# The second mixture's last chunk worked on by every expert, and padding that fetches distinct rows

### Which function is being tuned?

```python
def ffn(h, router_w, gate_up_proj, down_proj, ...):        # 4096 tokens, H = 256, E = 64 experts, I = 64, TOP_K = 8
    shared = silu(h @ shared_gate_w.T) * (h @ shared_up_w.T) @ shared_down_w.T
    shared = sigmoid(h @ shared_expert_gate_w.T) * shared
    top_vals, top_idx = top_k(softmax(h @ router_w.T), TOP_K)
    top_vals = top_vals / sum(top_vals, axis=-1, keepdims=True)
    comb = zeros((T, E)).at[arange(T)[:, None], top_idx].add(top_vals)
    def body(acc, (wgu, wd, w_e)):                          # once for each expert
        g, u = split(h @ wgu.T, 2, axis=-1)
        return acc + (silu(g) * u) @ wd.T * w_e[:, None]
    return scan(body, 0, (gate_up_proj, down_proj, comb.T)) + shared

x = x + 0.5 * ffn(layernorm(x))        # first mixture
x = x + attention(layernorm(x))        # linear attention, 16 heads
x = x + 0.5 * ffn(layernorm(x))        # second mixture, same weights
```

### Which lines change?

The second mixture lists only 7 of its 8 chunks: 224 columns of places, 288 tiles, 72 blocks. For the last chunk's 512 tokens, all 64 experts are computed in 32 pairs, each token's result weighted by `comb` (zero where the expert was not chosen); the pairs are issued among the gathers of results, six gathered rows to a pair. For that the weights are laid out in pairs, and four more DMAs bring the odd experts' down weights to partitions 64 to 127. The ring of gathered rows in the second mixture has 16 places and not 32. In both mixtures, places without a token fetch row 32p on partition p. Core of the diff:

```diff
+    CHUNKS = (NCH, NCH - 1)
+    SLOTS_OF = tuple(c * TT * TOPK for c in CHUNKS)
+    NB_OF = tuple((s + E) // BLK for s in SLOTS_OF)
+    PAIRS = E // 2
-    YR = 32
+    YR = (32, 16)
...
@@ sync: after the weights' reload
             for i in range(2):
                 load_d(i, w_reloaded)
+            at_even = wd[I:P, :].rearrange("p (k u h two c) -> p k u h two c", k=KH, h=2, two=2, c=I)
+            odd = down[:, :].rearrange("p (k u h two c) -> p k u h two c", k=KH, h=2, two=2, c=I)
+            for k in range(KH):
+                for h in range(2):
+                    sp.dma_start(at_even[:, k, :, h, 0, :], odd[:, k, :, h, 1, :]).then_inc(odd_loaded, 16)
             store_xn(2 * NCH - 1)
+            sp.wait_ge(comb_ready, 1)
+            sp.dma_start(comb_dram, expo.rearrange("p j n -> p (j n)")).then_inc(comb_stored, 16)
             experts(1)
+            for par in range(2):
+                sp.wait_ge(y_stored[par], 16 * (NB_OF[0] + NB_OF[1]) // 2)
+            c = NCH - 1
+            sp.dma_start(dx, xn_dram[c * CH:(c + 1) * CH, :].rearrange("(j p) h -> p j h", p=P)).then_inc(d_loaded, 16)
+            sp.dma_start(d_comb.rearrange("p j n -> p (j n)"), comb_dram).then_inc(d_loaded, 16)
...
@@ vector: idx in positions (pad_row holds 32p - 2048)
+                nc.vector.tensor_scalar(step_s, step_d, 0.0, pad_row[:, 0:1], ALU.is_equal, ALU.mult
+                                        ).then_inc(idx_step, 1)
...
@@ vector
+            def last_chunk():
+                rows = 0
+                for u in range(PAIRS):
+                    combine(1, rows, min(rows + 6, SLOTS_OF[1]))
+                    rows = min(rows + 6, SLOTS_OF[1])
+                    par = u % 2
+                    act = d_act[par]
+                    dve.wait_ge(d_th_ready, u + 1)
+                    if u >= 2:
+                        dve.wait_ge(d_down, u - 1)
+                    nc.vector.scalar_tensor_tensor(out=act, in0=d_th, scalar=1.0, in1=dg_ps[par][:, :],
+                                                   op0=ALU.add, op1=ALU.mult).then_inc(d_step, 1)
+                    dve.wait_ge(d_step, 2 * u + 1)
+                    nc.vector.tensor_tensor(act, act, du_ps[par][:, :], ALU.mult).then_inc(d_step, 1)
+                    dve.wait_ge(d_step, 2 * u + 2)
+                    nc.vector.tensor_tensor(act, act, dw_ps[par][:, :], ALU.mult).then_inc(d_act_ready, 1)
...
+                combine(1, rows, SLOTS_OF[1])
...
@@ tensor
+                def pair(u):
+                    par = u % 2
...
+                    if u >= 2:
+                        pe.wait_ge(d_act_ready, u - 1)
+                    for ps, c0 in ((dg_ps[par], 0), (du_ps[par], P)):
+                        for k in range(KH):
+                            nc.tensor.matmul(ps[:, :], wgu[:, k * E * P + u * 2 * P + c0:k * E * P + u * 2 * P + c0 + P],
+                                             dT[:, k, :], start=(k == 0), stop=(k == KH - 1))
+                    for a in range(2):
+                        i = nc.tensor.matmul(dw_ps[par][a * I:(a + 1) * I, :],
+                                             ident[0:E, 2 * u + a:2 * u + a + 1].broadcast_to([E, I]),
+                                             combT[0:E, :], start=True, stop=True)
+                    i.then_inc(pair_in_psum, 1)
+
+                def pair_down(u):
+                    pe.wait_ge(d_act_ready, u + 1)
+                    for j in range(TT):
+                        i = nc.tensor.matmul(dy_ps[j // 2][:, (j % 2) * H:(j % 2 + 1) * H],
+                                             d_act[u % 2][:, j * P:(j + 1) * P],
+                                             wd4[:, :, 4 * u:4 * u + 4:2, :],
+                                             start=False, stop=(u == PAIRS - 1 and j % 2 == 1))
+                    i.then_inc(d_down, 1)
...
+                for u in range(PAIRS):
+                    if u + 1 < PAIRS:
+                        pair(u + 1)
+                    pair_down(u)
```

More of the change, by code:

```diff
@@ L132, in macaron_kernel @@
         step_d = part(NT)
+        step_g = part(NT)
         hi_half = part(SLOTS)
@@ L146, in macaron_kernel @@
         ys = [part(BLK * H) for _ in range(2)]
+        at[0] = 0
+        yb1 = [part(H) for _ in range(YR[1])]
+        dT = part(KH * CH).rearrange("p (k n) -> p k n", k=KH)
+        combT = part(CH)
+        d_comb = part(TT * E).rearrange("p (j n) -> p j n", j=TT)
+        at_free = at[0]
+        dx = part(TT * H).rearrange("p (j n) -> p j n", j=TT)
+        at[0] = at_free
+        d_th = part(CH)
+        d_act = [part(CH) for _ in range(2)]
         def lent(region):
@@ L157, in macaron_kernel @@
         of_wd, of_wgu = lent(wd), lent(wgu)
-        yb = [of_wd(H) for _ in range(YR)]
+        yb0 = [of_wd(H) for _ in range(YR[0])]
+        yb = (yb0, yb1)
         u_gate = [of_wd(KH * CH).rearrange("p (k n) -> p k n", k=KH) for _ in range(2)]
@@ L266, in macaron_kernel @@
         y_stored = [sem(f"y_stored{i}") for i in range(2)]
-        yb_loaded = [sem(f"yb_loaded{i}") for i in range(YR)]
+        yb_loaded = [sem(f"yb_loaded{i}") for i in range(YR[0])]
         combined = sem("combined")
         out_stored = sem("out_stored")
+        comb_step = sem("comb_step")
+        comb_ready = sem("comb_ready")
+        comb_stored = sem("comb_stored")
+        odd_loaded = sem("odd_loaded")
+        d_loaded = sem("d_loaded")
+        dT_in_psum = sem("dT_in_psum")
+        combT_in_psum = sem("combT_in_psum")
+        dT_ready = sem("dT_ready")
+        combT_ready = sem("combT_ready")
+        pair_in_psum = sem("pair_in_psum")
+        d_th_ready = sem("d_th_ready")
+        d_step = sem("d_step")
+        d_act_ready = sem("d_act_ready")
+        d_down = sem("d_down")
+        d_added = sem("d_added")
         a_bn = sem("a_bn")
@@ L362, in experts @@
                     sp.wait_ge(combined, SLOTS)
-                with sp.Fori(0, NB // 2) as q:
+                with sp.Fori(0, NB_OF[f] // 2) as q:
                     for par in range(2):
@@ L390, in _, with store_out @@
                 load_d(i, w_reloaded)
+            at_even = wd[I:P, :].rearrange("p (k u h two c) -> p k u h two c", k=KH, h=2, two=2, c=I)
[3 more added lines that the diff above has]
+                    sp.dma_start(at_even[:, k, :, h, 0, :], odd[:, k, :, h, 1, :]).then_inc(odd_loaded, 16)
             store_xn(2 * NCH - 1)
+            sp.wait_ge(comb_ready, 1)
+            sp.dma_start(comb_dram, expo.rearrange("p j n -> p (j n)")).then_inc(comb_stored, 16)
             experts(1)
-            for c in range(NCH):
-                sp.wait_ge(combined, SLOTS + (c + 1) * TT * TOPK)
+            for par in range(2):
+                sp.wait_ge(y_stored[par], 16 * (NB_OF[0] + NB_OF[1]) // 2)
+            for i in range(2):
+                sp.wait_ge(xn_stored[i], 16 * NCH)
+            sp.wait_ge(comb_stored, 16)
+            c = NCH - 1
+            sp.dma_start(dx, xn_dram[c * CH:(c + 1) * CH, :].rearrange("(j p) h -> p j h", p=P)).then_inc(d_loaded, 16)
+            sp.dma_start(d_comb.rearrange("p j n -> p (j n)"), comb_dram).then_inc(d_loaded, 16)
+            def store_out(c):
                 sp.dma_start(out[c, :, :, :].rearrange("p j h -> p (j h)"),
                              tiles(c).rearrange("p j h -> p (j h)")).then_inc(out_stored, 16)
+            for c in range(CHUNKS[1]):
+                sp.wait_ge(combined, SLOTS + (c + 1) * FULL)
+                if c == CHUNKS[1] - 1:
+                    sp.wait_ge(d_added, 2)
+                    store_out(NCH - 1)
+                store_out(c)
             sp.wait_ge(out_stored, 16 * NCH)
@@ L450, in experts @@
                     pool.wait_ge(xn_stored[i], 16 * (NCH // 2) * (f + 1))
-                for t in range(NT):
+                for t in range(NB_OF[f] * BLK):
                     if t >= RING:
@@ L460, in combine @@
                 for par in range(2):
[L461 to L465, removed]
+                    pool.wait_ge(y_stored[par], 16 * sum(NB_OF[0:f + 1]) // 2)
+                ring = YR[f]
+                for i in range(SLOTS_OF[f]):
+                    c, k, j = i // FULL, i // TT % TOPK, i % TT
+                    if i >= ring:
+                        pool.wait_ge(combined, f * SLOTS + i - ring + 1)
                     at_col = (c * TT + j) * TOPK + k
                     nc.gpsimd.indirect_dma_start(
-                        out=yb[i % YR], out_offset=None, in_=y_dram,
+                        out=yb[f][i % ring], out_offset=None, in_=y_dram,
                         in_offset=bass.IndirectOffsetOnAxis(ap=pos_u[:, at_col:at_col + 1], axis=0)
-                        ).then_inc(yb_loaded[i % YR], 16)
+                        ).then_inc(yb_loaded[i % ring], 16)
             prepare()
@@ L533, in positions @@
                 act_e.wait_ge(half_ready, f + 1)
-                act_e.wait_ge(consts16, 4)
-                for i in range(SLOTS):
+                act_e.wait_ge(consts16, 6)
```

(144 more changed lines are left out.)

36 lines of the change are left out of this document (19 added, 17 removed).

### What did one profiled run look like?

How to read it: one execution, slowest core, us unless ns; L and a number is a source line. 1 busy time by engine, 2 the same in 40 slices (tenths; PEclk the granted TensorE clock), 3 DMA queues, 4 the chain that set the end, 5 groups by cost and what they waited for, 6 DMA issues and landing times. The chain is left out here.

```text
span 2061.9 us, 30801 instructions
## 1 busy us (share of the span) xinstructions
PE 1374.2 (67%) x8000; PEld 1040.8 (50%) x8001; DVE 1066.2 (52%) x3298; ACT 673.4 (33%) x1345; POOL 1122.3 (54%) x1203
## 2 busy tenths in 40 slices
PE   6868799999988024677777657899999984000000
PEld 5733588888876012334444522788888873000000
DVE  5889444444432455567757689344444432333333
ACT  3449344444432011233333268344444431000000
POOL 1100577777762677777500000777777753777776
PEclk8769899999998556788899679899999997555555
DMA  6600366666688333333200710566776685344433
GB/s 240 164 11 1 105 204 204 204 204 204 205 160 128 110 104 99 112 110 111 78 11 11 234 32 5 165 205 198 205 203 203 203 159 118 115 115 125 116 116 112
DMA packets 152783, 278.97 MB, mean 135 GB/s; under 512 B 21958, under 2 KB 112265, under 8 KB 151436
## 3 DMA queue, kind: packets, MB, share of 16 engines
q0 software_dynamic: 55296, 151.07, 29.3%
q1 hardware_dynamic: 97420, 127.17, 19.2%
HBM read 181.68 MB, written 96.47 MB: 135 GB/s over the span
## 5 line engine op out<-in xcount | busy, mean ns | idle before, releaser
L454 POOL DMA_INDIRECT work<-xn_dram,idx x640 | 605.1, 945 | 637.8 <-DVE idx L903 390.6
L467 POOL DMA_INDIRECT wd<-y_dram,pos_u x512 | 500.4, 977 | 208.9 <-issue 136.2
L955 DVE SCALAR_TENSOR_TENSOR x<-wd,w,x 128x256 f32<-128x256 f32 x512 | 237.0, 481 | 264.7 <-DMA wd<-y_dram,pos_u 264.6
L1321 PE MATMUL bank<-wd,work 64*128 x1280 | 326.3, 396 | 3.8 <-issue 1.9
L1302 PE MATMUL bank<-wgu,work 128*128 x2560 | 323.6, 281 | 2.4 <-DVE work L908 2.0
L1302 PEld LDWEIGHTS bank<-wgu,work 128*128 128x128 f32 x2560 | 309.6, 198 | 3.9 <-issue 3.7
L1321 PEld LDWEIGHTS bank<-wd,work 64*128 64x128 f32 x1280 | 230.9, 190 | 60.8 <-issue 31.4
L915 DVE SCALAR_TENSOR_TENSOR work<-work,bank 128x256 f32<-128x256 f32 x160 | 67.4, 421 | 362.0 <-ACT work L552 362.0
L1283 PE MATMUL bank<-ident,work 128*128 128x128 f32 x1280 | 169.5, 276 | 42.8 <-DMA work<-xn_dram,idx 42.8
L923 DVE COPY work<-bank 128x512 f32<-128x512 f32 x160 | 110.7, 692 | 149.5 <-PE bank L1321 149.5
L1283 PEld LDWEIGHTS bank<-ident,work 128*128 128x128 f32 x1280 | 147.7, 143 | 45.2 <-issue 45.2
(11 more groups left out here) (162 smaller groups left out, 1370.2 us busy)
## 6 DMA issues: line engine op xcount, KB each, us to landing
y_dram<-work SPq DMA_DIRECT2D x160, 512.0 KB, 3.3
wgu<-in_gate_up SPq DMA_DIRECT2D x8, 2048.0 KB, 9.7
work<-xn_dram,idx POOLq DMA_INDIRECT x640, 3.8
xn_dram<-work SPq DMA_DIRECT2D x16, 512.0 KB, 3.4
wd<-in_down SPq DMA_DIRECT2D x4, 2048.0 KB, 23.6
wd<-y_dram,pos_u POOLq DMA_INDIRECT x512, 2.8
result<-x SPq DMA_DIRECT2D x8, 512.0 KB, 3.5
x<-in_x SPq DMA_DIRECT2D x1, 3072.0 KB, 12.8
```

The lines of the kernel that those rows point to most:

```text
L454: nc.gpsimd.indirect_dma_start(out=xg[t % RING], out_offset=None, in_=xn_dram, in_offset=bass.IndirectOffsetOnAxis(ap=idx[:, t:t + 1], axis=0)
L467: nc.gpsimd.indirect_dma_start(out=yb[i % YR], out_offset=None, in_=y_dram, in_offset=bass.IndirectOffsetOnAxis(ap=pos_u[:, at_col:at_col ...
L955: nc.vector.scalar_tensor_tensor(out=x[:, t, :], in0=yb[i % YR], scalar=w8[:, w:w + 1], in1=x[:, t, :], op0=ALU.mult, op1=ALU.add).then_in ...
L1321: i = nc.tensor.matmul(y_ps[t // 2][:, (t % 2) * H:(t % 2 + 1) * H], aT[par][0:I, t * P:(t + 1) * P], wd2[:, :, bass.ds(e, P)], start=True ...
```

### How long did it take before?

| what | before |
|---|---|
| time, median of 3 | 2065.52 us (2062.33 to 2066.15) |
| the profiled execution's own time | 2063.97 us |
| its span | 2061.9 us |
| granted TensorE clock, mean | 0.818 |
| busy: PE, DVE, ACT, POOL | 1374.2, 1066.2, 673.4, 1122.3 us |
| fetches of expert inputs, `xn_dram` (POOL L454) | x640, 945 ns each on POOL |
| gathers of results, `y_dram` (POOL L467) | x512, 977 ns each on POOL |

### What was expected?

It took TensorE to bound the second mixture's expert blocks and the gathers to set the end. Its terms, -41 - 40 - 11 - 40 + 20 + 4 + 6 = -102 us, gave 1964 us, range 1930 to 2012.

### Faster or slower?

The kernel now needs 5.9% less time.

The changed kernel takes 1943.66 us (median, 1942.42 to 1945.44) against 2065.84 us for the kernel before beside it: a ratio of 0.9413, 95% interval 0.9398 to 0.9427, or 122 us less. The profiled execution's span went from 2061.9 to 1943.4 us (-118.5), the mean granted clock from 0.818 to 0.883. The busy time of TensorE rose from 1374.2 to 1514.4 us although the kernel is shorter: the dense work came on top.

The account below looks back on a forecast made before the run.

Parts of the forecast that it names:

- Eight blocks fewer: Second mixture's expert blocks, paced by TensorE: eight blocks removed at 5.14 us each, 41 us less.
- Distinct padding rows: Last, all-padding blocks of both mixtures: fetches of distinct rows instead of one save about 20 us each, 40 in all.
- 32 gathers fewer: Gathers of results in the second mixture, about 1.27 us each: 32 fewer save 40 us.
- a further store and the start of the dense chunk: One more output store and the dense chunk's start add about 6 us.
- The dense work hides behind the gathers: During the gathers: a pair of experts takes about 7.3 us against 7.6 for six gathers, so gathers set the end.
- The way to a slower kernel: TensorE stays at clock 0.50 during the gathers: 32 pairs at 14.6 us, about 2140 us; chance of slower 0.06.
- The odd experts' down weights: Four DMAs, 2 MB in 256-byte pieces, ahead of the store the listing awaits: an estimated 20 us added.
- Listing: Second mixture's listing, 86 us for 256 columns: 32 fewer columns save 11 us.
- the longer index arithmetic of both listings: Extra index steps add 4 us.

### Why the prediction came out as it did

The forecast was 1964 us as the likeliest (1930 to 2012), and 1943.66 us was measured: inside the range, 20 us below its middle. Its sum was -102 us where the profiled span moved by -118.5. Some terms were tried by themselves in later runs, beside which the kernel before took 2056.34 us, 9.5 us less than beside the changed kernel. Term by term:

- Eight blocks fewer, -41 us by 5.14 us a block. A block still takes 5.14 us after the change. Of the 60.9 us by which the second mixture's expert stage fell, 41.1 are these blocks.
- Distinct padding rows, -40 us. The gain was there and larger, by 6 us. The first mixture's stage fell by 26.4 us though its work is the same, the second's by 19.8 us beyond its blocks: 46.2 in all. The fetches of padding tiles landed after 3.8 instead of 9.4 us. With the rows alone put into the kernel before, it took 2019.68 us, 36.7 less; with one row put back into the changed kernel, its two expert stages rose by 21.0 and 22.7 us. So the 6 us belong to the first measurements; in the later runs the rows gave between 37 and 44 us.
- 32 gathers fewer, -40 us, and +6 us for a further store and the start of the dense chunk. The stage fell by 39.4 us: the 40 are there, and of the 6 only 1 or 2. The dense chunk starts beside the first gathers, and with its work left out altogether the stage is 286.5 us against 288.2.
- The dense work hides behind the gathers, 7.3 us a pair of experts against 7.6 us for six gathers. It hides, with more room than forecast. Where TensorE sets the pace, early on, a pair follows the last after 6.36 us (timeline of the changed kernel, TensorE):

```profile
1676.02 1.99 PE L1658 MATMUL bank<-wd,work 128*128 128x256 f32 x8
1677.85 3.60 PE L1646 MATMUL bank<-work,wgu 128*128 128x512 f32 x8
1681.38 1.07 PE L1650 MATMUL bank<-work,ident 64*64 64x512 f32 x4
1682.38 1.99 PE L1658 MATMUL bank<-wd,work 128*128 128x256 f32 x8
```

  The eight products of gate and up take 3.5 us to the next group, as forecast; the four that spread the weights (64x64, 512 columns) take 1.0 us and not the 1.8 that four of the eight would. The number of products in a pair was also miscounted: eight, four and eight, as the trace counts them, are 20 and not 24. That hardly moves the forecast, as 20 at its 0.112 us for 128 columns are 7.2 us. Later the gathers hold a pair to 7.5 us, as the waits of the stage show (who waited for whom: us in total, times, longest):

```profile
DVE x L1074 <- DMA work<-y_dram,pos_u: 104.8, 128, 8.0
...
PE bank L1658 <- DVE work L1309: 30.4, 24, 5.5
```

  VectorE waits for gathered rows, and TensorE for VectorE in turn.
- The way to a slower kernel was a TensorE that stays at clock 0.50 (1.2 GHz). It didn't come about: the first eight products of gate and up took 6.02 us, the next eight 3.70. From 1655 to 1695 us the granted clock was 0.85 on average, with TensorE busy for 35.3 of 40 us, and from 1692 to 1888 it was 1.00 (2.4 GHz). With the dense work left out it stood at 0.50 throughout the gathers. The Trainium skill ("TensorE: Matmul & The Clock Gate", What's actually happening) says that the throttled state is the default and activity releases it; the two runs agree.
- The odd experts' down weights, +20 us on the path for their four DMAs ahead of the store that the listing waits for. The place was right and the size too large: +12.1 us, and with the four moved behind that store they cost nothing (44.4 us of that stage against 45.0 before, and 1931.28 us in all). The 20 us was an estimate that no row gave, and it was added whole to a store that already waited behind the reload. The two waits overlap: the four DMAs held the queue for 46.09 us, and the store was issued 39 us later than before, but then landed after 7.8 us and not 34.6.
- Listing, -11 us for 32 columns, and +4 us for the longer index arithmetic of both listings. Both were about right. The first listing, with all its columns, takes 92.8 us (131.4 to 224.2) against 90.8 (129.4 to 220.2), 2 us more; the second fell by 8.5 us, which is those 11 less about 2. The other 2 of the 4 us at the start of the changed kernel are no index arithmetic: its first listing begins at 131.4 us in this trace, and between 127.8 and 129.5 us in the later runs of it, which change nothing ahead of that point but a constant.

The steps that failed are thus sizes: the odd weights' cost too large by 8 us (20 against 12.1), the padding's gain too small by 6 (40 against 46.2), the further store and the start of the dense chunk too large by about 5. All three go the same way, which is why the result lies below the middle of the range; the start, the listing and the attention came out 3 us longer than forecast.

The main cause of the 122 us, stated outright: the second mixture has 8 of 80 blocks less (41 us) and 32 of 256 gathers less (39 us) on stages that TensorE and the issue of gathers bound; the dense products that replace them run on a TensorE that had been idle, in time that the gathers need anyway, and lengthen it by 1 to 2 us; and the fetches of padding no longer read one row (about 46 us here). The 12 us of the odd weights go off that. In the later runs, against 2056.34 us, the last chunk taken out with the padding left on one row gave 1986.81 us (ratio 0.9663), the distinct rows alone 2019.68 us (0.9818).

What stays open: why 128 fetches of one row are slow was not taken further than that the transfers take longer, whichever kernel makes them. At the first mixture's end the DMA engines were busy for 0.83 of the time and moved 131 GB/s with one row (kernel before, 590 to 682 us), and 0.62 and 191 GB/s with distinct rows (changed kernel, 563 to 654 us). And no trace was taken of the kernel before where it is 9.5 us faster. The one-row fetches are a likely place, by an estimate: the rows gave 0.77 us for each tile that is padding alone in the first measurements (46.2 us over 60 tiles) and 0.64 in the later runs (43.6 us over 68), and the difference over 60 tiles is about 8 us.

### What carries over to other kernels?

An engine that idles beside a stage bound by something else can do more arithmetic than the frugal way needs, if that shortens the bound: here all 64 experts for 512 tokens, where 8 were wanted, cost 1 to 2 us at the end and 12 for the loading of the odd weights, and took away 80. Padding is work too: look at where it reads from, since a gather of one row 128 times cost the same to issue here and took more than twice as long to land. And on a queue, put what the next stage waits for ahead of what is needed later: the odd weights were issued at 1131 us and first read at 1676, and moving them behind the store is a further 12 us.

### What did the runs show of the hardware?

- An indirect DMA of 128 rows of 1 KB landed after 3.8 us when the rows were distinct, 32 KB apart, and after 9.4 us when all 128 were one row; POOL's time for it was 946 ns either way.
- Four DMAs with pieces of 256 bytes held the sync queue for 46.09 us behind the reload of 12.6 MB, and for 23.52 us when issued 23 us later behind it. In the first case the stretch from 1128 to 1185 us shows where they are (packets of the window):

```profile
DMA packets 9665, 15.34 MB, mean 269 GB/s; under 512 B 8384, under 2 KB 9024, under 8 KB 9024
```

  8384 of 9665 packets are under 512 bytes. The Trainium skill ("Perfetto Trace Analysis", What "DMA-bound" means) reads a queue's solid DMA slices as the writing of descriptors and advises large ones. The count of packets agrees, but the slice is not the writing alone: the same four DMAs held the queue half as long when the transfers ahead of them had got further. In both runs the hold ended 5 to 7 us after the last landing of the reload (at 1177.1 us after about 1172, and at 1175.7 after about 1169).
- Four 64x64 products of 512 columns, two to the lower and two to the upper half of the output's partitions, took 1.0 us to the start of the next group, and eight of 128x128 with as many columns 3.5 us: 0.25 us each against 0.44, at clock 1.00.
